# x1 written over x in four slots, context halves split a step ahead, and three batches merged on chip

## The edit

x1 is written over x, which gets four slots (x and x1 together had six). Normalised rows and context halves get two buffers each. The context of the batch that is being scored is split at the end of the step, one step before its use; before, it was split in the step of its use, between the statistics of x1 and GpSimd's normalised rows. The loads of x now wait for the store of the rows that held the slot. The end works in ten units of one or two groups, with the first preparation over 4 row blocks instead of 8. The last three batches aren't stored in their steps: VectorE merges their splines into the rows on chip, and they are stored whole, so 52 indirect DMAs are left.

```diff
-        X = sb("X", [P, 3, R, D], F32)
-        X1 = sb("X1", [P, 3, R, D], F32)
-        XH = sb("XH", [P, R, D], F32)
+        X = sb("X", [P, 4, R, D], F32)
+        XH = sb("XH", [P, 2, R, D], F32)
...
-        CTXH = sb("CTXH", [P, D], F32R)
-        CTXL = sb("CTXL", [P, D], F32R)
+        CTXH = sb("CTXH", [P, 2, D], F32R)
+        CTXL = sb("CTXL", [P, 2, D], F32R)
...
-        PLACES = [range(0, 8), range(8, 24), range(24, TT)]
+        PLACES = [range(0, 4), range(4, 12), range(12, 28), range(28, TT)]
+        UNITS = [[0], [1], [2], [3, 4], [5, 6], [7, 8], [9, 10], [11, 12], [13], [14, 15]]
+        KEPT = 3
...
         # SyncE, a step
+                if st.on(-2) and st.after(-2, 3):
+                    sp.wait_ge(ctx_low, st.batch(-2) - 2)
+                    load_context(st.batch(-2))
                 if st.on(2):
...
-                    for i in range(R):
+                    for i in range(R if b < NB - KEPT else 0):
...
-                if st.on(1) and st.on(-2):
-                    sp.wait_ge(x1_half, 2 * R * (st.batch(1) + 1))
-                    load(source, st.slot(1), st.batch(-2))
+                if st.on(-2) and st.after(-2, 4):
+                    b, slot = st.batch(-2), st.row_slot(-2)
+                    sp.wait_ge(y_out[slot], 16 * R * (b // 4))
+                    load_rows(source, b)
...
+            for n, b in enumerate(range(NB - KEPT, NB)):
+                for i in range(R):
+                    sp.wait_ge(merged, R * n + i + 1)
+                    sp.dma_start(outv[b, :, i, :], X[:, b % 4, i, :]).then_inc(y_out[b % 4], 16)
...
         # GpSimd
             def split_context(st):
-                if st.on(1):
-                    context = CTX[:, st.slot(1), :]
-                    if st.after(1, 1):
-                        wait_apart(pool, o_full, 2 * R * st.batch(1), p_apart)
+                if st.on(0):
+                    b = st.batch(0)
+                    context, high = CTX[:, st.slot(0), :], CTXH[:, b % 2, :]
+                    wait_apart(pool, ctx_mean, b + 1, p_apart)
+                    if b >= 2:
+                        wait_apart(pool, o_full, 2 * R * (b - 1), p_apart)
...
                 x1_statistics(st)
-                split_context(st)
+                first_rows(st)
                 coefficient(st)
-                first_rows(st)
                 centre_context(st)
                 y0_slices_of(st)
                 candidates(st)
                 first_output(st)
+                split_context(st)
                 x_rstd(st)
...
-                    if needs_gathered(st):
-                        wait_apart(pool, gathered, st.batch(2), p_apart)
+                    if st.after(2, 2):
+                        wait_apart(pool, gathered, st.batch(2) - 1, p_apart)
...
-            for t in range(TT):
-                pool.wait_ge(fin_ready, t // 8 + 1)
+            for t in range(TT - R * KEPT):
+                pool.wait_ge(fin_ready, UNIT_OF[t // 4][0] + 1)
                 nc.gpsimd.indirect_dma_start(
                     out_rows, bass.IndirectOffsetOnAxis(ap=IDX[:, t:t + 1], axis=0),
                     FIN[:, t, :], None).then_inc(scattered, 16)
...
         # VectorE
-                    nc.vector.scalar_tensor_tensor(X1[:, k, i, cols], OB[n % 2], COEF[:, i:i + 1],
+                    nc.vector.scalar_tensor_tensor(X[:, k, i, cols], OB[n % 2], COEF[:, i:i + 1],
                                                    X[:, k, i, cols], ALU.mult, ALU.add,
...
+            def merge(b, i):
+                t = R * b + i
+                chosen = OH[:, b % 3, i, 0, :].bitcast(U16).unsqueeze(2).to_broadcast([P, NT, DS])
+                nc.vector.copy_predicated(X[:, b % 4, i, :].rearrange("p (t j) -> p t j", j=DS), chosen,
+                                          FIN[:, t, :].unsqueeze(1).to_broadcast([P, NT, DS])).then_inc(merged, 1)
...
+            for u, unit in enumerate(UNITS):
+                while later and 4 * unit[-1] >= PLACES[later[0][0]][0]:
+                    place_next()
                 for k in range(SPLINE_OPS):
+                    if k == 1 and len(unit) == 1:
+                        continue
+                    spline_op(u, k, ready[unit[0]])
+                    if later:
+                        place_next()
...
+            dve.wait_ge(y0_ready, R * NB)
+            for b in range(NB - KEPT, NB):
+                for i in range(R):
+                    merge(b, i)
```

More of the change, by code:

```diff
@@ L63, in slot, with row_slot @@
         return (self.u - lag) % 3
+    def row_slot(self, lag):
+        return self.batch(lag) % 4
     def round(self, lag):
@@ L271, in build_kernel @@
         M2S = sb("M2S", [P, 4], BF16)
[L274 to L277, removed]
+        GX = X[:, 1]
+        GCTX = X[:, 2]
+        GC = X[:, 3]
+        GXT = XH[:, 0, :, :].rearrange("p i d -> p (i d)").rearrange("p (c n) -> p c n", n=S)
         GCT = OHT[:, :].bitcast(F32).rearrange("p (c k) -> p c k", k=KEYS)
@@ L299, in build_kernel @@
         SPR = Y0S_flat[:, 512:1024]
[L300 to L305, removed]
-               for n in range(2)]
-        FT = [X[:, 2, 2, 128 * n:128 * (n + 1)] for n in range(2)]
-        FT2 = [X[:, 2, 2, 256 + 128 * n:256 + 128 * (n + 1)] for n in range(2)]
-        RANGE = X[:, 2, 3, 0:2 * TT].rearrange("p (t w) -> p t w", w=2)
-        PLACES = [range(0, 8), range(8, 24), range(24, TT)]
+        U = XH[:, 1, 0, :]
+        U2 = XH[:, 1, 1, :]
+        VFRAC = XH[:, 1, 2, :]
+        FIN = XH[:, 1, 3, :].rearrange("p (t j) -> p t j", j=DS)
+        BIT = [CC[:, 256 * n:256 * (n + 1)].bitcast(U8) for n in range(4)]
+        SEL = [XH[:, 0, 2 * n:2 * n + 2, :].rearrange("p i d -> p (i d)").rearrange("p (a c) -> p a c", c=DS)
+               for n in range(2)]
+        FT = [CTX[:, 0, 128 * n:128 * (n + 1)] for n in range(2)]
+        FT2 = [CTX[:, 0, 256 + 128 * n:256 + 128 * (n + 1)] for n in range(2)]
+        RANGE = CTX[:, 1, 0:2 * TT].rearrange("p (t w) -> p t w", w=2)
+        PLACES = [range(0, 4), range(4, 12), range(12, 28), range(28, TT)]
+        UNITS = [[0], [1], [2], [3, 4], [5, 6], [7, 8], [9, 10], [11, 12], [13], [14, 15]]
+        UNIT_OF = {g: (u, m) for u, unit in enumerate(UNITS) for m, g in enumerate(unit)}
+        KEPT = 3
         PS = es.enter_context(nc.psum_tensor("PS", [P, 8, 512], F32))
@@ L322, in build_kernel @@
         CNTP = PS[:, 7, 0:KB * NB]
-        x_in = [sem(f"x_in{n}") for n in range(3)]
+        x_in = [sem(f"x_in{n}") for n in range(4)]
         ctx_in = [sem(f"ctx_in{n}") for n in range(3)]
-        y_out = [sem(f"y_out{n}") for n in range(3)]
+        y_out = [sem(f"y_out{n}") for n in range(4)]
         params_in = sem("params_in")
@@ L437, in normed_rows @@
         def normed_rows(st, lag):
-            return X[:, (NB - 1) % 3] if last_at(st, lag) else XH
-        def needs_gathered(st):
-            return st.after(2, 1) and not last_at(st, 2)
+            return XH[:, st.batch(lag) % 2]
         block = es.enter_context(nc.Block())
@@ L453, in _, with load_context, load_rows @@
         def _(sp):
-            def load(source, slot, batch):
-                sp.dma_start(CTX[:, slot, :], ctx[batch, KEYS - P:KEYS, :]).then_inc(ctx_in[slot], 16)
-                sp.dma_start(X[:, slot].rearrange("p i d -> p (i d)"), source[batch]).then_inc(x_in[slot], 16)
+            def load_context(b):
+                sp.dma_start(CTX[:, b % 3, :], ctx[b, KEYS - P:KEYS, :]).then_inc(ctx_in[b % 3], 16)
+            def load_rows(source, b):
+                sp.dma_start(X[:, b % 4].rearrange("p i d -> p (i d)"), source[b]).then_inc(x_in[b % 4], 16)
             sp.dma_start(MASKW, mask).then_inc(mask_in, 16)
[L459 to L462, removed]
+            for b in range(3):
+                load_context(b)
+                load_rows(xv, b)
             sp.dma_start(GB[:, 0:NC], gamma.rearrange("(c p) -> p c", p=P),
@@ L497, in general @@
                 sp.wait_ge(g_out, 16 * NB + 16)
-                for n in range(3):
-                    sp.wait_ge(x_in[n], 16)
+                for n in range(4):
                     sp.dma_start(X[:, n].rearrange("p i d -> p (i d)"), x1_dram[n]).then_inc(g_again, 16)
@@ L506, in _ @@
                 steps(sp, lambda st: step(st, xv))
-            for n in range(3):
-                sp.wait_ge(y_out[n], 16 * R * len(range(n, NB, 3)))
+            for n, b in enumerate(range(NB - KEPT, NB)):
+                for i in range(R):
+                    sp.wait_ge(merged, R * n + i + 1)
+                    sp.dma_start(outv[b, :, i, :], X[:, b % 4, i, :]).then_inc(y_out[b % 4], 16)
+            for n in range(4):
+                sp.wait_ge(y_out[n], 16 * R * len(range(n, NB, 4)))
         @block.gpsimd
@@ L655, in first_output @@
                             wait_apart(pool, normed_last, st.batch(2) + 1, p_apart)
-                        nc.gpsimd.tensor_scalar(X1[:, k, i, :], X1[:, k, i, :], YA[:, i:i + 1],
+                        rows = X[:, st.row_slot(2), i, :]
```

(104 more changed lines are left out.)

43 lines of the change are left out of this document (24 added, 19 removed).

## What the kernel has to compute

```python
# x (16,512,1024) f32, ctx (16,512,1024) f32, mask (16,512); 64 tiles of 16 features, grid of 16
x1 = x + tanh(g_xattn) * attention(layernorm(x), ctx, mask)      # the mask leaves the last 128 keys
z = layernorm(x1)
xf = layernorm(z) * gamma + beta
best_cluster = argmax(sign(xf) @ cluster_sigs.T)
tile_idx     = argmax over the tiles in that cluster of sign(xf) @ tile_sigs.T
x_slice = xf[row, 16 features of tile_idx]
mn, mx  = min / max of x_slice over all rows of all batches that chose this tile
u  = clip((x_slice - mn) / (mx - mn + 1e-8), 0, 1 - 1e-6)
gi = int(u * 16)
delta = (bases[tile_idx, j, gi] + slopes[tile_idx, j, gi] * (u - gi/16) * 16) * output_scale[tile_idx]
out = zeros; out[row, those 16 features] = delta
y = x1 + tanh(g_ffn) * (z + out)
```

## The kernel as it stood

| | before |
|---|---|
| median of 3 runs | 645.73 us |
| profiled execution, its own time | 640.55 us |
| its span in the trace | 638.8 us |
| PE busy | 471.0 us (74%) |
| GpSimd (POOL) busy | 455.9 us (71%) |
| VectorE (DVE) busy | 453.0 us (71%) |
| ScalarE (ACT) busy | 357.2 us (56%) |
| granted TensorE clock, mean | 0.865 |

### Its profile

How to read it: one execution, slowest core, us unless ns; L and a number is a source line. 1 busy time by engine, 2 the same in 40 slices (tenths; PEclk the granted TensorE clock), 3 DMA queues, 4 the chain that set the end, 5 groups by cost and what they waited for, 6 DMA issues and landing times.

```text
span 638.8 us, 10971 instructions
## 1 busy us (share of the span) xinstructions
PE 471.0 (74%) x3574; PEld 379.0 (59%) x3576; DVE 453.0 (71%) x1036; ACT 357.2 (56%) x675; POOL 455.9 (71%) x629
## 2 busy tenths in 40 slices
PE   2998998797989789797979797988736525367000
PEld 1987787787869677686868686868524412122000
DVE  4248586888979797786778787959684658999300
ACT  2557576696959678595858596857537411123000
POOL 2316576889897988979686879887888570577774
PEclk9999698999989999997989899979859656688555
DMA  8604343452707164351516170720303020000000
GB/s 299 212 1 166 132 166 133 166 181 117 286 16 294 66 232 152 146 230 69 224 74 223 75 297 13 287 114 20 132 1 132 25 108 0 4 6 7 6 7 4
DMA packets 19771, 76.98 MB, mean 121 GB/s; under 512 B 6256, under 2 KB 7424, under 8 KB 17664
## 3 DMA queue, kind: packets, MB, share of 16 engines
q1 hardware_dynamic: 17376, 75.73, 30.7%
q0 software_dynamic: 2048, 0.53, 0.4%
q10 hardware_dynamic: 288, 0.00, 0.0%
HBM read 42.17 MB, written 34.08 MB: 119 GB/s over the span
## 4 chain that ended last, share of the span: by engine, by line
PE 62%; POOL 15%; issue 14%; DVE 4%; ACT 2%; DMA 1%; ACTq 0%; POOLq 0%; DVEq 0%
PE PS L945 19%; POOL out_dram L690 10%; PE PS L958 10%; PE PS L924 9%; PE PS L1008 6%; PE PS L1010 5%; PE PS L1009 4%; PE PS L987 2%; PE PS L976 2%; PE PS L974 1%; PE PS L996 1%; DMA G<-in_g_ffn_dram 1%; PE PS L942 1%; ACT JUNK L791 1%; ACT SG L727 1%
## 5 line engine op out<-in xcount | busy, mean ns | idle before, releaser
L727 ACT ACTIVATE SG<-PS,GB 128x512 f16<-128x512 f32 x128 | 99.0, 778 | 108.9 <-PE PS L958 107.7
L1305 DVE SCALAR_TENSOR_TENSOR X<-PS,COEF,X 128x512 f32<-128x512 f32 x128 | 94.5, 741 | 79.7 <-PE PS L1010 78.4
L945 PE MATMUL PS<-CT,XT 128*128 128x128 f32 x1024 | 135.1, 278 | 0.0
L945 PEld LDWEIGHTS PS<-CT,XT 128*128 128x128 f32 x1024 | 124.0, 192 | 3.8 <-issue 3.8
L958 PE MATMUL PS<-IDENT,XH 128*128 128x128 f32 x480 | 81.8, 299 | 22.0 <-issue 22.0
L690 POOL DMA_INDIRECT out_dram<-X,IDX x64 | 64.4, 1006 | 40.6 <-DVE X L1515 21.4
L958 PEld LDWEIGHTS PS<-IDENT,XH 128*128 128x128 f32 x480 | 63.9, 153 | 44.2 <-issue 31.6
L1008 PE MATMUL PS<-CTXH,PTH 128*128 128x512 f32 x128 | 66.8, 522 | 31.3 <-issue 30.0
L1334 DVE COPY_PREDICATED XH<-KBITS,XH 128x1024 f32<-128x1024 int32 (+3 forms) x180 | 84.4, 542 | 3.3 <-DVE XH L1334 0.3
L1352 DVE BATCH_NORM_STATS2 ST<-X 128x6 f32<-128x512 f32 x128 | 81.5, 680 | 4.0 <-DMA X<-in_x_dram 4.0
L656 POOL TENSOR_SCALAR X<-X,YA,YC 128x1024 f32<-128x1024 f32 x64 | 79.4, 1259 | 4.8 <-POOL YC L647 4.8
(11 more groups left out here) (173 smaller groups left out, 901.8 us busy)
## 6 DMA issues: line engine op xcount, KB each, us to landing
X<-in_x_dram SPq DMA_DIRECT2D x16, 2048.0 KB, 9.9
out_dram<-X SPq DMA_DIRECT2D x64, 512.0 KB, 2.9
CTX<-in_ctx_dram SPq DMA_DIRECT2D x16, 512.0 KB, 4.3
out_dram<-X,IDX POOLq DMA_INDIRECT x64, 2.1
SLOPE<-L_ffn_spline_slopes_dram SPq DMA_DIRECT2D x1, 64.0 KB, 4.7
XN<-_L_ffn_spline_bases_dram SPq DMA_DIRECT2D x1, 64.0 KB, 2.3
XN<-L_ffn_spline_slopes_dram SPq DMA_DIRECT2D x1, 64.0 KB, 2.2
G<-in_g_xattn_dram ACTq DMA_DIRECT2D x1, 0.5 KB, 3.0
```

The source lines that it names most:

```text
L727: nc.scalar.activation(out, source, function, **more).then_inc(bank_free, 1)
L945: mm = nc.tensor.matmul(keys[:, i, :], XT[:, c % 4, i * P:(i + 1) * P], CT[:, c, :], start=False, stop=(c == NC - 1 and i == R - 1))
L1305: nc.vector.scalar_tensor_tensor(X1[:, k, i, cols], OB[n % 2], COEF[:, i:i + 1], X[:, k, i, cols], ALU.mult, ALU.add, accum_out=OSUM[:, i, ...
```

## Expected

The prediction took middle steps to be bound by a chain through GpSimd, and the end by GpSimd's 64 scatters. Its sum was 645.7 - 42 (steps) - 17 (end) = 587 us, range 572 to 608.

## Timing with the edit

Run time went down by 7.1%.

| | before | changed |
|---|---|---|
| median | 646.82 us (4 runs, 641.25 to 648.3) | 599.99 us (4 runs, 598.92 to 601.89) |
| ratio to before | | 0.9294, 95% interval 0.9231 to 0.9357 |
| profiled execution, own time | 640.55 us | 599.09 us |
| its span | 638.8 us | 597.3 us |
| row indices ready (end of the steps) | 528.7 us | 499.7 us |

The kernel is faster by 46.8 us by the medians. The two spans differ by 41.5 us: 29.0 in the steps, 12.5 in the end.

The account below looks back on a forecast made before the run.

Parts of the forecast that it names:

- the split as the piece on the path: Middle steps: moving the context split behind the output rows takes 3.8 us out of TensorE's wait for GpSimd's normalised rows.
- the next limit at about 28 us a step: Middle steps: GpSimd becomes the limit, near 28 us a step where the steps took 31.
- the separate buffers of x, x1 and normalised rows: Steps: these buffers remove waits that cost nothing here, so no gain was counted for them.
- Its way to the other side: Steps and tail: readout waits elsewhere, root of x delayed some 1.9 us in 14 steps; 656 us; slower by over 1%: 0.04.
- 3.0 us in 14 steps, 42 us: Steps: the gain taken from moving the split, 3.0 us in each of 14 steps, 42 us.
- the two terms of the sum: Whole kernel: 42 us off the steps and 17 us off the end, taken from 645.7 us.
- 17 us forecast: End: gain taken as 17 us rather than 20, because VectorE's end with merges comes about level with GpSimd's.
- about 20 us for GpSimd: End: GpSimd saves about 20 us by twelve scatters fewer and a start perhaps 4 us earlier.
- 15.8: End: twelve of GpSimd's 64 scatters fewer, 1.31 us apart, give 15.8 us.
- the 1.30 forecast: End: each of VectorE's twelve 128x1024 merges priced like its predicated copy of that size, 1.30 us; 15.6 us together.
- its adverse case: Tail in the 656 us case: merges and scatters fight for the memory; slower by over 1% given 0.04.

## Looking back

### Why the prediction was right, and where its terms were off

**The main cause of the outcome.** Splitting the context one step ahead, behind GpSimd's other work, takes 3.8 us of GpSimd time from between the factors of x1 and the normalised rows that TensorE waits for. That move alone, with two buffers for each half and made in the kernel of before, took it from 642.6 to 612.7 us, with the end of the steps at 499.8 us where the full change has 499.7. With GpSimd's order put back in the changed kernel it took 639.5 us instead of 600.0. The steps give 29.0 of the 41.5 us between the two profiled spans. The other 12.5 us come from the end: 10.7 from keeping three batches on chip, 1.8 from smaller units.

**Direction, path and place.** The forecast was 587 us, range 572 to 608; 599.99 us were measured. It named the split as the piece on the path and GpSimd as the next limit at about 28 us a step. The middle steps are 28.0 us, and with the subtraction of the split cut to 64 of its 1024 columns, which takes 2.0 us of GpSimd's busy time out of each, they were 26.0. It held the separate buffers of x, x1 and normalised rows to be worth nothing, and the steps indeed ended as early without them (499.8 us). Its way to the other side, that TensorE would wait elsewhere and the split would only delay the root of x, didn't come about. The root, which the next softmax needs, is later, and VectorE waits up to 3.7 us for it, but the shorter wait for the rows outweighs this.

**The term that was mis-sized: 3.0 us in 14 steps, 42 us.** The forecast took the step before as 31 us. That was one step, from 311.8 to 342.8, with a granted clock of 0.89. Twelve middle steps took 29.3 us in the mean, 27.9 to 29.2 where the clock was 1.00 and 31.9 where it was 0.84. GpSimd's floor of 28.0 was right, so the middle steps gave 1.4 us each in the mean, 16.6 us in all, and 4.0 of these came from the first of the twelve alone. Another 12.4 us came before and behind the twelve, and weren't taken apart further. Together it was 29.0 us, not 42.

**Luck in the number.** By the profiled spans the two terms of the sum missed 17.5 us (42 and 17 us forecast, 29.0 and 12.5 found). The medians show a gain of 46.8 us where the spans show 41.5, because the profiled execution of before, 640.55 us, lay under all four of its runs (641.25 to 648.3). That the forecast missed the median by 13 us and not by more is owed in part to this. The runs of before lie within 7 us and the changed kernel's within 3. As the changed kernel's middle steps take 28.0 us at a clock of 0.94 as at 1.00, the clock may make that difference, but this isn't shown: over thirteen more runs of before the mean clock (0.863 to 0.877) followed the time only loosely.

**What the sum left out: the clock is part of the wait's price.** In the kernel with GpSimd's order put back, TensorE stood idle in one piece of 3.46 us a step. Its clock was 1.00 ahead of this piece and half of that for some 7 us behind it, 0.89 over the whole step in eight steps of twelve, most of which took 31.0 us. With one wait more, which cut the idle time into two pieces of 1.6 us, the clock was 0.89 in four steps of twelve and 0.94 to 1.00 in the others, all steps but one took 27.9 to 29.9 us, and the kernel 624.6 us instead of 639.5. Over fifteen steps 11.9 of the 15.3 us saved are TensorE's own busy time. The Trainium skill, on its page "TensorE: Matmul & The Clock Gate", section "HAM oscillation — how this bites in real kernels", tells of such a loop, in which a wait between bursts of matmuls makes the gate throttle again so that each burst starts slow. These traces agree, with 31.0 us at 0.89 against 29.1 at 1.00 in the kernel with the order put back, though with two pieces of 1.6 us the clock fell in some steps too. So the 642.6 us of before and the 639.5 us of the kernel with the order put back look alike, but the second has an end that is 12 us shorter and steps that are 12 us longer.

**The end: 17 us forecast, 12.5 measured.** The forecast had about 20 us for GpSimd, from a start of the scatters 4 us earlier and twelve scatters fewer, and took 17 because VectorE's merges would end level with it. With all 64 scatters left and small units alone, the first scatter started 7.9 us earlier, but only 1.8 us were left of it at the end: one scatter took 3.64 us and another waited 3.04 us, beside VectorE's preparation and copies. Keeping three batches on chip gave 10.7 us, not 15.8. VectorE's merges took 1.19 us each, near the 1.30 forecast, and the last one ended 8.7 us before the last scatter began, so the two were not level. But six scatters beside the merges took 2.05 us instead of 0.96, which cost 6.5 us. The forecast named merges and scatters fighting for the memory only in its adverse case, and priced it at nothing there as in the sum. With the stores of the kept rows held back until the merges were done, five scatters beside the merges still took 2.05 us and all of those beside the stores 0.96, so it is VectorE and not the stores. The Trainium skill, on its page "SBUF — State Buffer", section "Who interferes with whom", says that a VectorE instruction with two SBUF inputs contends with a GpSimd instruction that reads SBUF; for `tensor_tensor` it infers that the writing of descriptors isn't held up. For the merge, a predicated copy with mask and data in SBUF, the measurement decides: most scatters beside it took twice as long.

### What to carry to other kernels

Take the price of a step from all its repetitions and their granted clocks, not from one. A step whose length follows the clock is bound by TensorE's path, and one that is flat over the clock by something else. When work is moved off a path, ask whether its new place sets the next limit, and add up that engine's own time in a step to find the floor. An idle piece on TensorE can cost its length and slow matmuls behind it, so two short ones can be cheaper than one long one, as here. Before VectorE is given work beside scatters that GpSimd issues, price the scatters at their slower pace.

### What the runs showed of the hardware that was not expected

- One wait more on TensorE made a kernel 15 us faster (639.54 to 624.59 us), by cutting an idle piece of 3.46 us into two of 1.62 and 1.64 us. TensorE's clock was at half for some 7 us behind the one piece, and for none to some 7 us behind the two.
- Beside back-to-back predicated copies of 128x1024 with a 16-bit mask and f32 data in SBUF (1.19 us each), an indirect DMA on GpSimd took 2.05 us and kept step with every second copy, but for the first one beside them where the stores were held back (0.96 us). Beside 512 KB stores from SyncE's queue it took 0.96 us.
